# A third home for the transposed probabilities, and a new order of the small work in a causal attention and mixture-of-experts block

## The chip, the cores and the metric

One core of one Trainium2 chip. The metric is the device time of one execution in microseconds, here of the only core that runs. The engines of the core are TensorE (PE in the profile, PEld for its weight loads), VectorE (DVE), ScalarE (ACT), GpSimd (POOL) and SyncE (SP), each with its own instruction stream; they wait for each other by semaphores only.

## The reference

Eight sequences of 512 tokens of width 128 go through one transformer block, with all arithmetic in float32:

```
x = x + attn(layernorm(x))          # 8 heads, one shared key and value head, causal
x = x + moe(layernorm(x))           # 9 experts, 2 per token
attn: q = xn @ Wq + bq + pe;  k = xn @ Wk + bk + pe;  v = xn @ Wv + bv
      p = softmax(mask(q k^T / sqrt(128)));  out = (p v) @ Wo
moe:  top 2 of softmax(x @ Wr), weights rescaled to sum 1
      sum over both experts of w * ((silu(x Wg) * (x Wu)) @ Wd)
```

## The kernel before

The work is done sequence by sequence (a batch, b = 0 to 7), and in a batch head by head (a step, s = 0 to 7). Batches 0 and 7 are written out; batches 1 to 6 are three passes of a loop whose body holds two of them. Each engine has its own function `body`, an order written out by hand. Nothing is scheduled at run time.

To keep float32 accuracy with fast matmuls, an operand is split in a rounded part and a remainder, and a product is three matmuls (`pairs`, lines 521, 522 and 525). The values are multiplied by the output weights ahead of the attention (`values`), so that a head's result is summed over all heads in one bank, o_bank.

In step s TensorE does, in this order: the scores of head s, in four rows of 128 queries, each as wide as the causal mask leaves (`scores`; row 0 is line 597); at some steps a block of values; the transposes of the probabilities of head s-1 (`transposes`, line 623), in three groups j = 0, 1, 2 of four, three and three 128x128 blocks; the attention products of head s-2 (`attend`, lines 643 to 651), part 0 between the second and the third group; more values; at some steps a piece of the previous batch's routing (`residual`, `normed`, `logits`, `ranks`) or the next batch's input; and the queries of head s+2.

VectorE adds the bias to the queries of head s+1 (`queries`, line 1092), masks the four score rows and takes their maxima (`masked`, line 1104, semaphore dve_negs), takes the reciprocals of the row sums (`inverse`, line 1111, dve_ri), and takes the remainders of the transposed probabilities of head s-1 (`weights_rest`, line 1116, dve_pTl). In between lie, at fixed steps, moments and normalisations of the next batch's input and the previous batch's second layer norm (`moments`, `norm_in`, `norm_mid`), its routing choice (`choose`) and, in step 7, the placing of its tokens (`place`).

ScalarE takes the exponentials of the four rows with their sums (`exps`, line 904), copies the three transposed groups of head s-1 out of their banks (`evacuate`, line 918, act_pT), copies values, and scales the fourth row by its reciprocal (`normalise`, line 911). GpSimd splits the queries of head s+1 (`query_parts`, lines 419 and 421), scales the first three rows (`normalise`, line 428, pool_pn), and in steps 0 to 2 sends out the previous batches' tokens by eight indirect DMAs (`dispatch`, line 406); it also computes the reciprocal deviations (`rstds`, line 395). In batches 0 and 1 it splits the expert weights instead.

The score rows 0 and 1 share bank 0, row 2 has bank 1, row 3 bank 2. The transposed groups take banks 3 and 4 in turn, ten 128x128 blocks a head in three groups, so that group 2 of a head goes to the bank that group 0 of the same head has just left. Groups 0 and 1 are free once ScalarE's copy and VectorE's remainder are done; group 2 has no remainder.

```
t_bank = [bank[3], bank[4]]
if j == 0: pe.wait_ge(pool_pn, ...)            # rows 0 to 2 scaled
elif j == 1: pe.wait_ge(act_pT, 24 * b + 3 * h)
else: pe.wait_ge(dve_pTl, 16 * b + 2 * h + (1 if j == 2 else 0))
last = pe.transpose(t_bank[(3 * h + j) % 2][...], pr[...], ident)
```

After the last batch follow 72 tiles of 128 token rows through the experts, in groups of eight (line 496 sends the results, lines 809 and 820 are TensorE's), and a final sum.

Of the kernel before, what the change touches and what calls it, by code (L numbers as in the profile page):

```python
# [35 lines left out]
B, T, D = 8, 512, 128  # L36
# [78 lines left out]
def block_kernel(nc, x, wq, bq, wkv, bkv, wo, wr, wg, wu, wd, consts, dest, positions, out):  # L115
    ctx = ExitStack()
    with ctx:
# [130 lines left out]
        s_bank = [bank[0][:, 0:128], bank[0][:, 128:384], bank[1][:, 0:384], bank[2][:, 0:512]]  # L248
        t_bank = [bank[3], bank[4]]
        o_bank = bank[5]  # L250
# [140 lines left out]
        def _(pool):  # L391
# [32 lines left out]
            def normalise(b, h):  # L424
                pool.wait_ge(dve_ri, 16 * b + 2 * h + 1)
                for qt in range(QT - 1):
                    p = pr[:, h % 2, PR[qt]:PR[qt + 1]]
                    pool.tensor_tensor(p, p, rinv[:, h % 2, qt:qt + 1].broadcast_to((128, (qt + 1) * 128)),  # L428
                                       ALU.mult).then_inc(pool_pn, 1)
# [9 lines left out]
            def body(b, last):  # L439
                early = isinstance(b, int) and b < 2  # L440
                for s in range(H):
                    if s < H - 1:
                        query_parts(b, s + 1)
                    elif not last:
                        query_parts(b + 1, 0)
                    if not early and s < 3:
                        dispatch(b - 2, 3 * s, min(3 * s + 3, SCATTERS))
                    if early and b == 0 and s > 0:
                        split_expert(s - 1)
                    if early and b == 1 and s < 2:  # L450
                        split_expert(H - 1 + s)
                    if s == 2 and not last:
                        rstds(b + 1, 0)
                    if s == 3 and not (early and b == 0):
                        rstds(b - 1, 1)
                    if s == 3 and not early:
                        release(b - 2)
                    normalise(b, s)

# [57 lines left out]
        def _(pe):  # L517
# [69 lines left out]
            def scores(b, h, qt, odd):  # L587


                w = (qt + 1) * 128  # L590
                if qt == 0:
                    if not (isinstance(b, int) and b == 0 and h == 0):

                        pe.wait_ge(dve_negs, 32 * b + 4 * h)
                    pe.wait_ge(dve_q, 8 * b + h + 1)

                    ins = pe.matmul(s_bank[0], qT_in[:, h % 2, 0:128], kT_in[:, odd, 0:w], start=True, stop=True)
                else:
                    if qt == 1:
                        pe.wait_ge(pool_ql, 8 * b + h + 1)  # L600
                        if h == 0:
                            pe.wait_ge(dve_kl, b + 1)
                    ins = pairs(s_bank[qt], [q[:, h % 2, qt * 128:w] for q in qT],
                                [k[:, odd, 0:w] for k in kT])
                ins.then_inc(pe_s, 1)

            def transposes(b, h, j):
# [4 lines left out]

                if first and j < 2:
                    pe.wait_ge(dve_wlo, 4)
                elif j == 1:
                    pe.wait_ge(act_pT, 24 * b + 3 * h)
                else:
                    pe.wait_ge(dve_pTl, 16 * b + 2 * h + (1 if j == 2 else 0))
                blocks = [(kt, qt) for kt in ((0,), (1,), (2, 3))[j] for qt in range(kt, QT)]
                for n, (kt, qt) in enumerate(blocks):  # L620
                    if (kt, qt) == (0, QT - 1):
                        pe.wait_ge(act_pn, 8 * b + h + 1)
                    last = pe.transpose(t_bank[(3 * h + j) % 2][:, n * 128:(n + 1) * 128],  # L623
                                        pr[:, h % 2, PR[qt] + kt * 128:PR[qt] + (kt + 1) * 128], ident)
# [230 lines left out]
            pe.wait_ge(ld_moe, LD_MOE)  # L855
            pe.wait_ge(pool_gu, E)
            m_transpose(0, 0)
            attend(B - 1, H - 1, 0)
# [14 lines left out]
        def _(act):  # L873
# [34 lines left out]
            def normalise(b, h):  # L908
                act.wait_ge(dve_ri, 16 * b + 2 * h + 2)
                p = pr[:, h % 2, PR[QT - 1]:PR[QT]]  # L910
                act.activation(p, p, ACT.Copy, scale=rinv[:, h % 2, QT - 1:QT]).then_inc(act_pn, 1)

            def evacuate(b, h, j):
# [3 lines left out]
                dst = (pTh[:, h % 2, 0:512], pTh[:, h % 2, 512:896], pT23[:, h % 2, :])[j]  # L917
                act.copy(dst, t_bank[(3 * h + j) % 2][:, 0:(512, 384, 384)[j]]).then_inc(act_pT, 1)  # L918

# [9 lines left out]
            def body(b, first, last, odd):  # L929
                for s in range(H):  # L930
# [10 lines left out]
                    exps(b, s, 0)  # L941
                    exps(b, s, 1)
                    if s in (0, 1, 3, 4, 5):
                        values(b, {0: 0, 1: 2, 3: 4, 4: 6, 5: 7}[s])
                    if has_one:
                        evacuate(*one, 0)
                    exps(b, s, 2)
                    if has_one:
                        evacuate(*one, 1)
                    if s == H - 1 and not last:  # L950
                        project_k(b + 1, 1 - odd)
                    exps(b, s, 3)
                    if has_one:
# [74 lines left out]
        def _(dve):  # L1028
# [79 lines left out]

            def inverse(b, h, q0, q1):
                dve.wait_ge(act_p, 32 * b + 4 * h + q1)  # L1110
                dve.reciprocal(rinv[:, h % 2, q0:q1], rsum[:, h % 2, q0:q1]).then_inc(dve_ri, 1)  # L1111

            def weights_rest(b, h, j):
                dve.wait_ge(act_pT, 24 * b + 3 * h + j + 1)
                at, n = ((0, 512), (512, 384))[j]
                dve.tensor_tensor(pTl[:, h % 2, at:at + n], t_bank[(3 * h + j) % 2][:, 0:n],  # L1116
                                  pTh[:, h % 2, at:at + n].bitcast(F32), ALU.subtract).then_inc(dve_pTl, 1)
# [151 lines left out]
            def body(b, first, last, odd):  # L1269
                at = count["n"]  # L1270
                for s in range(H):
# [6 lines left out]
                    for qt in range(QT):  # L1278
                        masked(b, s, qt)
                    if s in (0, 1, 3, 4):  # L1280
                        values(b, {0: 0, 1: 2, 3: 4, 4: 6}[s])
                    if s == H - 1 and not last:
                        keys(b + 1, 1 - odd)
                        queries(b + 1, 0)
                    if has_one:
                        weights_rest(*one, 0)
                    inverse(b, s, 0, 3)
                    if has_one:
                        weights_rest(*one, 1)
                    if s == H - 1 and not last:  # L1290
                        key_rest(b + 1, 1 - odd)
                    inverse(b, s, 3, 4)
                    if first:
                        if s == 0:
                            loaded()
                        if s == H - 1:
                            destinations()
                    if not last:
                        if s == 1:
                            moments(b + 1, 0, stats, mv)  # L1300
                        if s == 4:
                            norm_in(b + 1)
                    if not first:
                        if s == 2:
                            residual(b - 1)
                            moments(b - 1, 1, stats2, mv2)
                        if s == 3:
                            norm_mid(b - 1)
                        if s == 6:
                            choose(b - 1, 0)  # L1310
                            choose(b - 1, 1)
                        if last and s == 0:
# [135 lines left out]
```

## Time and profile before

| | |
|---|---|
| median of three runs | 692.11 us (692.0 to 694.83) |
| profiled execution | 692.43 us, span 690.5 us, granted TensorE clock 0.975 |
| TensorE busy | 605.9 us, 88% |
| VectorE busy | 503.1 us, 73% |
| GpSimd busy | 414.5 us, 60% |
| ScalarE busy | 400.2 us, 58% |

The attention of the eight batches takes the first 500 us or so, the experts the rest. TensorE's busy time is modelled with overlapping matmuls, so the share says how little it idles and not how near it is to its peak. Idle time is put down to what the profile shows ending it.

### The profile page before, as it was taken

Reading aid. Unit: us, or ns where it says so; the run is one execution under the profiler, and the core shown is the slowest. Engines: PE = TensorE matmul, PEld = TensorE weight load, DVE = VectorE, ACT = ScalarE, POOL = GpSimd, SP = SyncE. Lnnn points to the kernel's source line nnn. Section 1 sums busy time; section 2 is a strip of 40 time slices with the busy share of each in tenths; the row PEclk is TensorE's granted clock in tenths of the full one; section 3 lists DMA queues with packets and bytes.
Section 4 is the critical chain, followed back from the end, with each engine's and each line's share of the span. In section 5 each row is a group of like instructions: output and inputs, shape, how many; then the busy total and the mean of one; then the engine's idle time right before and its main releaser. Section 6 shows DMA issues by size and latency. Waiting matters only on the chain.

```text
span 690.5 us, 14178 instructions
## 1 busy us (share of the span) xinstructions
PE 605.9 (88%) x3851; PEld 531.7 (77%) x3852; DVE 503.1 (73%) x1576; ACT 400.2 (58%) x1095; POOL 414.5 (60%) x503
## 2 busy tenths in 40 slices
PE   7899999889878989997898989898899899999950
PEld 6778887778767867775787777777789899999950
DVE  5877787777768787885878787877768655555636
ACT  3777766766565756764665766675554344444420
POOL 4998954785477549646854874684464744444430
PEclk9999999999999999999999999999999999999995
DMA  9211400000000000000000000001012322222229
GB/s 274 64 58 43 116 1 1 13 20 2 2 24 8 0 5 27 0 0 14 20 0 0 24 8 0 13 20 31 1 51 74 86 70 61 61 61 61 63 68 332
DMA packets 34860, 30.78 MB, mean 45 GB/s; under 512 B 4880, under 2 KB 31216, under 8 KB 34800
## 3 DMA queue, kind: packets, MB, share of 16 engines
q1 hardware_dynamic: 30160, 20.51, 10.7%
q0 software_dynamic: 4352, 8.99, 3.8%
q10 hardware_dynamic: 288, 0.66, 0.3%
q8 instruction: 17, 0.28, 0.2%
q14 instruction: 43, 0.35, 0.2%
HBM read 17.93 MB, written 12.21 MB: 44 GB/s over the span
## 4 chain that ended last, share of the span: by engine, by line
PE 50%; DVE 14%; POOL 12%; issue 11%; ACT 7%; DMA 3%; SPq 1%; DVEq 0%; ACTq 0%; POOLq 0%
PE bank L521 8%; PE bank L522 7%; PE bank L525 7%; PE bank L623 6%; PE bank L820 6%; POOL xs_dram L406 4%; ACT pr L904 4%; PE bank L809 3%; POOL pr L428 3%; PE bank L649 2%; POOL qT L421 2%; DVE pTl L1116 2%; ACT pTh L918 2%; DMA wd_sb<-y_dram 1%; PE bank L643 1%
## 5 line engine op out<-in xcount | busy, mean ns | idle before, releaser
L904 ACT ACTIVATE pr<-pr,nmax 128x128 f32<-128x128 f32 (+3 forms) x256 | 144.0, 563 | 134.7 <-DVE nmax L1104 134.5
L428 POOL TENSOR_TENSOR pr<-pr,rinv 128x128 f32<-128x128 f32 (+2 forms) x192 | 116.3, 636 | 32.1 <-DVE rinv L1111 31.4
L623 PE MATMUL bank<-cst,pr 128*128 128x128 f32 x640 | 94.9, 279 | 34.9 <-DVE pTl L1116 28.6
L623 PEld LDWEIGHTS bank<-cst,pr 128*128 128x128 f32 x640 | 71.8, 141 | 61.6 <-DVE pTl L1116 43.5
L496 POOL DMA_INDIRECT y_dram<-pr,wgu_in x72 | 69.2, 962 | 76.3 <-ACT pr L998 71.8
L1104 DVE CUSTOM_DVE_ANT_0 pr<-bank,cst 128x128 f32<-128x128 f32 (+3 forms) x256 | 112.4, 484 | 3.6 <-PE bank L525 1.3
L419 POOL CAST qT<-qT_in 128x512 fp32r<-128x512 f32 x64 | 39.7, 621 | 115.3 <-DVE qT_in L1092 115.1
L1116 DVE TENSOR_TENSOR pTl<-bank,pTh 128x512 fp32r<-128x512 f32 (+1 forms) x128 | 79.5, 622 | 26.2 <-ACT pTh L918 23.1
L421 POOL TENSOR_TENSOR qT<-qT_in,qT 128x512 fp32r<-128x512 f32 x64 | 82.4, 1288 | 5.1
L918 ACT CAST pTh<-bank 128x512 fp32r<-128x512 f32 (+1 forms) x128 | 67.5, 528 | 16.8 <-PE bank L623 16.8
L1092 DVE SCALAR_TENSOR_TENSOR qT_in<-bank,bq_sb,pe_sb 128x512 f32<-128x512 f32 x64 | 47.6, 744 | 37.4 <-PE bank L525 31.0
L406 POOL DMA_INDIRECT xs_dram<-payload,slot x64 | 63.4, 990 | 18.5 <-issue 16.4
L998 ACT ACTIVATE pr<-bank,wgu_in 128x128 f32<-128x128 f32 x72 | 26.5, 368 | 77.7 <-PE bank L820 77.7
L521 PE MATMUL bank<-kT,qT 128*128 128x256 f32 (+2 forms) x192 | 70.6, 368 | 0.8 <-POOL qT L421 0.8
L522 PE MATMUL bank<-kT,qT 128*128 128x256 f32 (+2 forms) x192 | 65.3, 340 | 0.0
L525 PE MATMUL bank<-kT,qT 128*128 128x256 f32 (+2 forms) x192 | 65.1, 339 | 0.0
L820 PE MATMUL bank<-wd_sb,pr 128*128 x432 | 60.4, 276 | 0.7 <-ACT pr L998 0.7
L521 PE MATMUL bank<-wgu_sb,xsT 128*128 x144 | 53.9, 374 | 1.6 <-issue 1.6
L820 PEld LDWEIGHTS bank<-wd_sb,pr 128*128 128x128 f32 x432 | 54.2, 193 | 0.9 <-issue 0.8
L1359 DVE TENSOR_TENSOR pr<-pT,bank 128x352 f32<-128x352 f32 x72 | 37.4, 520 | 23.4 <-ACT pT L992 17.3
L643 PE MATMUL bank<-pTh,vwh 128*128 128x512 f32 (+1 forms) x128 | 52.4, 410 | 0.0
L904 ACT ACTIVATION_READ_ACCUMULATOR pr<-pr,nmax 128x1 f32 x256 | 49.1, 192 | 0.0
(175 smaller groups left out, 1537.1 us busy)
## 6 DMA issues: line engine op xcount, KB each, us to landing
wgu_in<-xs_dram SPq DMA_DIRECT2D x72, 65.0 KB
x_all<-L_attn_x SPq DMA_DIRECT2D x8, 256.0 KB, 5.4
out<-x_all SPq DMA_DIRECT2D x8, 256.0 KB, 6.5
wgu_in<-L_ffn_Wg SPq DMA_DIRECT2D x9, 176.0 KB, 2.3
wgu_in<-L_ffn_Wu SPq DMA_DIRECT2D x9, 176.0 KB, 2.5
wd_sb<-L_ffn_Wd SPq DMA_DIRECT2D x2, 576.0 KB, 5.9
y_dram<-pr,wgu_in POOLq DMA_INDIRECT x72
xs_dram<-payload,slot POOLq DMA_INDIRECT x64, 2.3
```

The costliest lines, as they stand in the source:

```text
L406: pool.indirect_dma_start(xs_dram[:, :], bass.IndirectOffsetOnAxis(ap=slot[:, k, t:t + 1], axis=0), payload[:, t, k, :], None).then_inc(xs ...
L421: pool.tensor_tensor(qT[1][:, h % 2, :], qT_in[:, h % 2, :], qT[0][:, h % 2, :].bitcast(F32), ALU.subtract).then_inc(pool_ql, 1)
L428: pool.tensor_tensor(p, p, rinv[:, h % 2, qt:qt + 1].broadcast_to((128, (qt + 1) * 128)), ALU.mult).then_inc(pool_pn, 1)
L521: pe.matmul(out, w[0], x[0], start=True, stop=False)
L522: pe.matmul(out, w[1], x[0], start=False, stop=False)
L525: return pe.matmul(out, w[0], x[1], start=False, stop=True)
L623: last = pe.transpose(t_bank[(3 * h + j) % 2][:, n * 128:(n + 1) * 128], pr[:, h % 2, PR[qt] + kt * 128:PR[qt] + (kt + 1) * 128], ident)
L820: last = pe.matmul(bank[7][:, 0:D], hidT[:, i % 2, c * 128:(c + 1) * 128], wd_flat[:, bass.ds(e * (IC * D) + c * D, D)], start=(c == 0), s ...
L904: act.activation(p, p, ACT.Exp, bias=nmax[:, h % 2, qt:qt + 1], scale=-1.0, accum_out=rsum[:, h % 2, qt:qt + 1]).then_inc(act_p, 1)
L918: act.copy(dst, t_bank[(3 * h + j) % 2][:, 0:(512, 384, 384)[j]]).then_inc(act_pT, 1)
L1104: dve.tensor_tensor_reduce(out=pr[:, h % 2, PR[qt]:PR[qt + 1]], in0=s_bank[qt], in1=cst[:, C_MASK + T - w:C_MASK + T], scale=-SCALE, scala ...
L1116: dve.tensor_tensor(pTl[:, h % 2, at:at + n], t_bank[(3 * h + j) % 2][:, 0:n], pTh[:, h % 2, at:at + n].bitcast(F32), ALU.subtract).then_i ...
```

## The change

The third group of transposes gets a bank of its own, bank 0, which it shares with score rows 0 and 1: it waits until VectorE has masked both, and the next head's row 0 waits until ScalarE has copied the group out. The last head's group, which is followed by the experts' first transpose in bank 0, gets a wait of the same kind there.

ScalarE takes all four exponentials ahead of the three copies; the value copy stands ahead of the fourth. VectorE takes one reciprocal a head instead of two, behind the fourth row; values come ahead of it and both remainders behind it. The moments, `norm_in`, `norm_mid` and `choose` move ahead of the reciprocal; the previous batch's second moments go from step 2 to step 3, `norm_mid` from 3 to 4, `norm_in` from 4 to 5. GpSimd scales after two scatters of a step instead of three, and computes the reciprocal deviations after the scaling.

```diff
-        t_bank = [bank[3], bank[4]]
+        t_bank = [bank[3], bank[4], bank[0]]
...
             def normalise(b, h):
-                pool.wait_ge(dve_ri, 16 * b + 2 * h + 1)
+                pool.wait_ge(dve_ri, 8 * b + h + 1)
...
                     if not early and s < 3:
-                        dispatch(b - 2, 3 * s, min(3 * s + 3, SCATTERS))
+                        dispatch(b - 2, 3 * s, 3 * s + 2)
...
+                    if s == 3 and not early:
+                        release(b - 2)
+                    normalise(b, s)
+                    if not early and s < 2:
+                        dispatch(b - 2, 3 * s + 2, 3 * s + 3)
                     if s == 2 and not last:
                         rstds(b + 1, 0)
                     if s == 3 and not (early and b == 0):
                         rstds(b - 1, 1)
-                    if s == 3 and not early:
-                        release(b - 2)
-                    normalise(b, s)
...
                         pe.wait_ge(dve_negs, 32 * b + 4 * h)
+                    if not (isinstance(b, int) and b == 0 and h < 2):
+
+                        pe.wait_ge(act_pT, 24 * b + 3 * h - 3)
...
-                if first and j < 2:
+                if j == 2:
+                    if isinstance(b, int) and (b, h) == (B - 1, H - 1):
+                        pe.wait_ge(dve_negs, 4 * H * B)
+                    else:
+                        pe.wait_ge(dve_negs, 32 * b + 4 * h + 6)
+                elif first:
                     pe.wait_ge(dve_wlo, 4)
-                elif j == 1:
-                    pe.wait_ge(act_pT, 24 * b + 3 * h)
                 else:
-                    pe.wait_ge(dve_pTl, 16 * b + 2 * h + (1 if j == 2 else 0))
+                    pe.wait_ge(dve_pTl, 16 * b + 2 * h - 1 + j)
...
+            pe.wait_ge(act_pT, 3 * H * B)
             m_transpose(0, 0)
...
                     exps(b, s, 0)
                     exps(b, s, 1)
+                    exps(b, s, 2)
                     if s in (0, 1, 3, 4, 5):
                         values(b, {0: 0, 1: 2, 3: 4, 4: 6, 5: 7}[s])
+                    exps(b, s, 3)
                     if has_one:
                         evacuate(*one, 0)
-                    exps(b, s, 2)
-                    if has_one:
                         evacuate(*one, 1)
                     if s == H - 1 and not last:
                         project_k(b + 1, 1 - odd)
-                    exps(b, s, 3)
                     if has_one:
                         evacuate(*one, 2)
                     normalise(b, s)
...
-            def inverse(b, h, q0, q1):
-                dve.wait_ge(act_p, 32 * b + 4 * h + q1)
-                dve.reciprocal(rinv[:, h % 2, q0:q1], rsum[:, h % 2, q0:q1]).then_inc(dve_ri, 1)
+            def inverse(b, h):
+                dve.wait_ge(act_p, 32 * b + 4 * h + 4)
+                dve.reciprocal(rinv[:, h % 2, :], rsum[:, h % 2, :]).then_inc(dve_ri, 1)
...
-                    if s in (0, 1, 3, 4):
-                        values(b, {0: 0, 1: 2, 3: 4, 4: 6}[s])
                     if s == H - 1 and not last:
                         keys(b + 1, 1 - odd)
                         queries(b + 1, 0)
+                    if not last:
+                        if s == 1:
+                            moments(b + 1, 0, stats, mv)
+                        if s == 5:
+                            norm_in(b + 1)
+                    if not first:
+                        if s == 3:
+                            moments(b - 1, 1, stats2, mv2)
+                        if s == 4:
+                            norm_mid(b - 1)
+                        if s == 6:
+                            choose(b - 1, 0)
+                            choose(b - 1, 1)
+                    if s in (0, 1, 3, 4):
+                        values(b, {0: 0, 1: 2, 3: 4, 4: 6}[s])
+                    inverse(b, s)
                     if has_one:
                         weights_rest(*one, 0)
-                    inverse(b, s, 0, 3)
-                    if has_one:
                         weights_rest(*one, 1)
                     if s == H - 1 and not last:
                         key_rest(b + 1, 1 - odd)
-                    inverse(b, s, 3, 4)
```

## Rows read from the trace of the kernel before

**Rows 1.** The page, part 4: the chain that ended last, by engine.

```profile
PE 50%; DVE 14%; POOL 12%; issue 11%; ACT 7%; DMA 3%; SPq 1%; DVEq 0%; ACTq 0%; POOLq 0%
```

**Rows 2.** Stretches: length, busy PE PEld DVE ACT POOL, clock, DMA share, GB/s.

```profile
249.05:309.56 60.51, 54.81 (x328) 46.25 (x327) 48.56 (x163) 40.36 (x110) 39.63 (x51) 1.00 0.03 9
309.56:374.20 64.64, 56.31 (x329) 47.54 (x328) 49.28 (x164) 40.15 (x110) 39.77 (x51) 0.97 0.03 9
13.80:65.70 51.90, 47.56 (x276) 40.29 (x275) 40.69 (x126) 37.08 (x104) 47.45 (x56) 1.00 0.26 76
435.90:498.20 62.30, 55.12 (x324) 47.25 (x323) 47.53 (x172) 39.61 (x109) 38.07 (x50) 0.97 0.07 18
...
321.54:324.80 3.26, 3.26 (x12) 2.69 (x11) 0.43 (x2) 1.42 (x3) 2.94 (x5) 0.51 0.14 46
```

**Rows 3.** Waits from 249.05 to 309.56: total us, times, longest.

```profile
PE bank L623 <- DVE pTl L1116: 2.4, 2, 1.4
...
PE bank L623 <- POOL pr L428: 1.0, 2, 0.7
```

**Rows 4.** Timeline, TensorE: start, length, instruction, idle before and its releaser.

```profile
250.19 0.38 PE L597 MATMUL bank<-kT_in,qT_in 128*128 128x128 f32 x2
...
253.17 0.47 PE L521 MATMUL bank<-wvo_sb,xnT 128*128 128x512 f32 x1 [0.92 <-DVEq L1181]
...
257.05 0.55 PE L623 MATMUL bank<-cst,pr 128*128 128x128 f32 x3 [0.95 <-DVE pTl L1116]
...
280.05 0.55 PE L623 MATMUL bank<-cst,pr 128*128 128x128 f32 x3 [1.42 <-DVE pTl L1116]
...
282.48 0.38 PE L597 MATMUL bank<-kT_in,qT_in 128*128 128x128 f32 x2
...
289.31 0.38 PE L597 MATMUL bank<-kT_in,qT_in 128*128 128x128 f32 x2
...
305.30 0.47 PE L521 MATMUL bank<-xnT,wk_sb 128*128 128x512 f32 x1 [1.26 <-DVE xnT L1068]
...
320.58 0.55 PE L623 MATMUL bank<-cst,pr 128*128 128x128 f32 x3 [3.87 <-DVE pTl L1116]
```

**Rows 5.** Timeline, ScalarE, step 5 of the same batch.

```profile
290.75 0.40 ACT L904 ACTIVATE pr<-pr,nmax 128x128 f32<-128x128 f32 x1 [1.35 <-DVE nmax L1104]
...
291.15 0.49 ACT L904 ACTIVATE pr<-pr,nmax 128x256 f32<-128x256 f32 x1
...
292.48 0.59 ACT L918 CAST pTh<-bank 128x512 fp32r<-128x512 f32 x1
292.95 0.63 ACT L904 ACTIVATE pr<-pr,nmax 128x384 f32<-128x384 f32 x1
...
293.92 0.74 ACT L904 ACTIVATE pr<-pr,nmax 128x512 f32<-128x512 f32 x1
...
294.64 0.48 ACT L918 COPY pT<-bank 128x384 f32<-128x384 f32 x1
```

**Rows 6.** Timeline, GpSimd and VectorE, the same batch.

```profile
254.15 0.61 POOL L419 CAST qT<-qT_in 128x512 fp32r<-128x512 f32 x1 [2.24 <-DVE qT_in L1092]
...
266.65 0.17 DVE L1053 TENSOR_SCALAR veps<-mv 128x4 f32<-128x4 f32 x1
...
273.51 1.04 POOL L395 TENSOR_TENSOR rstd<-veps,half 128x4 f32<-128x4 f32 x1
...
273.92 0.87 DVE L1046 BATCH_NORM_STATS2 stats<-x_all 128x6 f32 x4
...
274.54 1.75 POOL L428 TENSOR_TENSOR pr<-pr,rinv 128x128 f32<-128x128 f32 x3
275.35 0.97 DVE L1053 TENSOR_SCALAR veps<-mv 128x4 f32<-128x4 f32 x1
...
301.29 0.17 DVE L1147 COPY lg<-bank 128x36 f32<-128x36 f32 x1
...
304.39 0.15 DVE L1159 TENSOR_TENSOR gap<-top 128x4 f32<-128x4 f32 x1
```

More of the change, by code:

```diff
@@ L622, in transposes @@
                         pe.wait_ge(act_pn, 8 * b + h + 1)
-                    last = pe.transpose(t_bank[(3 * h + j) % 2][:, n * 128:(n + 1) * 128],
+                    last = pe.transpose(t_bank[j][:, n * 128:(n + 1) * 128],
                                         pr[:, h % 2, PR[qt] + kt * 128:PR[qt] + (kt + 1) * 128], ident)
@@ L908, in normalise @@
             def normalise(b, h):
-                act.wait_ge(dve_ri, 16 * b + 2 * h + 2)
+                act.wait_ge(dve_ri, 8 * b + h + 1)
                 p = pr[:, h % 2, PR[QT - 1]:PR[QT]]
@@ L917, in evacuate @@
                 dst = (pTh[:, h % 2, 0:512], pTh[:, h % 2, 512:896], pT23[:, h % 2, :])[j]
-                act.copy(dst, t_bank[(3 * h + j) % 2][:, 0:(512, 384, 384)[j]]).then_inc(act_pT, 1)
+                act.copy(dst, t_bank[j][:, 0:(512, 384, 384)[j]]).then_inc(act_pT, 1)
             def normed(b):
@@ L1115, in weights_rest @@
                 at, n = ((0, 512), (512, 384))[j]
-                dve.tensor_tensor(pTl[:, h % 2, at:at + n], t_bank[(3 * h + j) % 2][:, 0:n],
+                dve.tensor_tensor(pTl[:, h % 2, at:at + n], t_bank[j][:, 0:n],
                                   pTh[:, h % 2, at:at + n].bitcast(F32), ALU.subtract).then_inc(dve_pTl, 1)
@@ L1297, in body @@
                             destinations()
[L1298 to L1302, printed above, removed]
                     if not first:
@@ L1305, in body @@
                             residual(b - 1)
[L1306 to L1311, printed above, removed]
                         if last and s == 0:
```

## The prediction

> **What bounds the kernel now.** I read the page's busy shares and chain first, then busy time by stretches of one batch, then the waits inside one batch, then the timeline of that batch. TensorE is busy for 88% of the span (table above) and holds half of the chain that ended last [rows 1]. So nothing is gained but by closing TensorE's gaps, and the shares don't say where they are. The stretches do: a batch in the middle takes 60.51 us, TensorE busy for 54.81 of them; a batch entered through the loop's back edge takes 64.64 with 56.31 busy [rows 2]. The difference, 5.7 us a batch, is idle. The waits of the middle batch put 2.4 us of it, in two pieces, on the third group of transposes waiting for the remainders (dve_pTl), and 1.0, in two pieces, on the first group waiting for GpSimd's scaling [rows 3]. The timeline shows where: 0.92 at the values after the slots are placed, 0.95 and 1.42 at the third transposes of heads' steps 0 and 3, 1.26 at the key projection of step 7 [rows 4]. A step without a wait takes what TensorE's work takes: 6.83 us from 282.48 to 289.31 [rows 4]. The six waits sum to 0.92 + 0.95 + 1.42 + 1.26 + 1.0 = 5.55, which is the 5.7 within rounding.
>
> **The change, part by part** (s is the head's step; times in us after a batch's first score matmul, at 250.19 in rows 4).
>
> Third group to bank 0. Its wait for dve_pTl goes: 0.95 and 1.42 in the middle batch. It now waits for the masks of score rows 0 and 1. Those are VectorE's first work of the step, done about 1.6 after the scores start, and the group stands about 5 into the step, so this wait costs nothing. What it adds is a wait at the next scores: bank 0 has to be copied out by ScalarE (act_pT). Behind that wait stands all of TensorE. When is the copy over? In step 5 the scores start at 289.31 [rows 4] and the first exponential at 290.75, 1.4 later. The four take 0.40 + 0.49 + 0.63 + 0.74 = 2.3. A value copy adds about 0.5. Then come three copies, which follow each other at 0.48 at most, 1.4 [rows 5]. That is 1.4 + 2.3 + 0.5 + 1.4 = 5.6 after the scores start, 5.1 without a value copy. TensorE's own work in a step with a value copy is 6.8 and more, in the shortest step (6, neither values nor queries, each three matmuls and 0.7) about 5.4. I cost it at nothing, with a cover of 0.3 to 1.2; once that is gone each tenth is paid in every step.
>
> Exponentials first, one reciprocal. ScalarE has the same instructions in another order, VectorE one small one less (64 in all, about 0.1 each). GpSimd's scaling can start when all four exponentials are done instead of three: later by up to 0.7. Its cover is the whole next score block, 1.9 and more. The chain from VectorE's query bias to the end of its remainders grows to about 0.7 + 0.3 + 2.3 + 0.5 + 0.6 + 0.7 + 0.6 = 5.7, still under 6.8.
>
> Work ahead of the reciprocal. The moments, the two normalisations and the routing choice move from after the remainders to beside the exponentials, where VectorE has nothing due. The routing choice runs from 301.29 to 304.54 (its last instruction 304.39 + 0.15) [rows 6] and VectorE then starts the remainder of the normalised input, which TensorE's key projection awaits: 1.26 [rows 4]. After the move the choice ends some 2.3 sooner, but one reciprocal and both remainders (1.4) now come behind it, and ScalarE's scaling of head 6 has to precede its copy of xnT. I get this wait at 0.65. With step 7 earlier, the slots are placed earlier too, since that rests on ScalarE's last exponential of the gap and 1.8 us of small VectorE work: its wait falls from 0.92 to about 0.2. The second moments leave step 2 for step 3; in step 2 they held up the next query bias until 276.3 (the variance instruction, 275.35 + 0.97) [rows 6], and with it masks, exponentials and the third group of step 3. In step 3 VectorE then has 0.7 + 1.7 + 1.6 to 2.4 (moments, below) + 0.7 + 0.2 + 1.25 = 6.1 to 6.9 against TensorE's 7.1: just covered.
>
> GpSimd. From 254.15 to 276.29 (274.54 + 1.75) it never rests: three query splits, eight scatters, three scalings and a 1.04 rstd [rows 6], and TensorE's first group waits for it twice, 1.0 together [rows 3]. The scalings now stand ahead of the third scatter of steps 0 and 1 and ahead of the rstd. In order of time the last scaling (step 2) comes only 1.04 sooner, because the scatters moved behind one scaling are still ahead of the next. The queue moved past is GpSimd's own; the query split behind the moved scatter comes 0 later than before, since the sum is the same. TensorE, relieved of 0.7 + 0.95 before that, comes to this scaling sooner than GpSimd: I keep 0.6 of wait in step 3.
>
> The moved blocks meet GpSimd. The same tiny instruction on the variance took 0.17 alone and 0.97 beside GpSimd's scaling, so the block of moments, 273.92 to 276.32 here, takes 2.4 or, without the 0.8, 1.6 [rows 6]. By the Trainium skill, SBUF — State Buffer, section Who interferes with whom, VectorE and GpSimd share one pair of ports that is locked for a whole instruction, so the later one blocks; by that rule the moved blocks would block against the query splits (1.29 each) where they used to block against scalings. On the rule's account each of three blocks a batch could lose one such instruction, 3.9 us, and the gain would nearly vanish; by the row it is 0.8 a block.
>
> Sum for a middle batch: 5.55 goes, 0.65 + 0.2 + 0.6 = 1.45 stays, net 4.1. From this I take 0.7 for one stretch of 0.8 in step 1 or 3 and hand-overs that I rounded away: 3.4. Bounds: 4.1 above; below, 1.9, if steps 0 and 3 give back their third-group gain to a later reciprocal.
>
> Batches after a back edge (two). TensorE idles 3.87 there, waiting for the remainders behind VectorE's late start of the loop body [rows 4]. Now the third group waits only for the masks, 1.7 sooner, but the second values of the step wait for VectorE about as long in sum, so this gives little. After that idle time the granted clock was 0.51 for 3.3 us (the 1.2 GHz level) [rows 2], costing the difference of the busy times, 56.31 - 54.81 = 1.5. Idle time in two shorter pieces may keep the clock; I take half, 0.7: 4.1 each. Bounds 1.9 and 5.6.
>
> Batch 0 takes 51.90 with GpSimd busy for 47.45 [rows 2]; its expert splits aren't touched, and values(0) is copied one exponential later there (0.6 lost in step 0): 0.7 gained, bounds -0.5 and 2. Batch 1 still has two splits: 3.0. The last batch (62.30, TensorE busy 55.12) [rows 2] has table work on VectorE in step 3, onto which the second moments now fall, taken off step 2: 2.0, bounds 0 and 4. At the end the attention of the last head waits for the remainders anyway: 0.3. The expert stage is unchanged and starts earlier by the whole.
>
> Total: 0.7 + 3.0 + 3 x 3.4 (batches 2, 4, 6) + 2 x 4.1 (3, 5) + 2.0 + 0.3 = 24.4. The profiled execution took 692.43, span 690.5; 692.4 - 24.4 = 668. It stood 0.3 above the median of 692.11, which rounds away.
>
> **The rivals.**
> (a) The gains of steps 0 to 3 end at GpSimd: the late reciprocal and its unbroken queue set the first group of transposes. For it: 22.1 us without rest in three steps. Against: it is 7.4 a step, little over TensorE's 7.1. Then a batch gains 1.04 (rstd) and step 7's 0.6 + 0.2, about 1.8; seven batches, 12 us: 680.
> (b) The moved blocks stall against GpSimd's query splits, whole instructions at a time. For it: 0.97 against 0.17. Against: in the masks, beside the same splits now, no such stretch. Three blocks by 1.29 less the cover of about 0.5 in steps 3 to 5: 2.3 back of 3.4 a batch, so 16 back of 24: 684.
> (c) Slower: bank 0 closes a ring. Scores wait for ScalarE's third copy, which stands behind the fourth exponential; where ScalarE's scaling waits for a reciprocal that itself waits behind moments or choice, the next step's exponentials start late, and so does the next copy. It decides from the point at which the copy ends later than TensorE's step is long, 5.4 to 7.1 against my 5.1 to 5.6; to lose over all it must add more than 5.5 a batch. With copies ending at 7.7 in each of eight steps a batch takes 61.9, 1.4 more; seven of them: 702. Against: ScalarE is busy only 40 of 60 us.
> (d) The third group's wait was only the visible one, and another as long stands right behind it each time (scores behind the queries' bias): 692.
>
> **How the numbers follow.** Forecast 0.66, (a) 0.12, (b) 0.08, (c) 0.08, (d) 0.06. Its own range is 661 to 677. For 8 in 10 I go up to 689, over (a) and (b), leaving out (c), (d) and a little below 660. A measurement of this kernel tells about 0.5%, 3.5 us, from no change. Faster is the forecast, (a) and (b), 0.86; same is (d), 0.06; slower is (c), 0.08.
>
> **What would show it.** The middle batch's period should fall from 60.5 to about 57, TensorE's busy time in it staying at 54.8. The wait of L623's third group for pTl should be absent; a wait of the first score matmul for ScalarE's copy of the third group must not appear, or (c) holds. The key projection's wait should be half. A wait of the first group for GpSimd should remain in step 3 alone; in steps 0 to 3 all over, (a) holds. The variance instruction at 0.97 in most batches, or moments over 2.4, means (b). Wrong would be a period above 58.7 or below 56.

## The result, and the profile after

The kernel after takes 658.47 us (657.99 to 663.08, four runs) against 693.47 for the kernel before on the same chip: ratio 0.951 [0.946, 0.956]. Beside the later experiments it took 658.46, ratio 0.953 [0.950, 0.956]. That is 35 us less by the medians, where 24.4 were forecast. The direction was right, and most of the places. The size was not: 658.5 lies below 660, the lower end of the range. The profiled execution took 658.74, span 656.8, so 33.7 of the span have gone, and it is these that have to be found.

The page after, parts 1 and 4, answering [rows 1] and the table of before:

```profile
span 656.8 us, 14080 instructions
...
PE 598.0 (91%) x3851; PEld 533.6 (81%) x3852; DVE 488.2 (74%) x1512; ACT 399.5 (61%) x1095; POOL 413.4 (63%) x503
...
PE 55%; DVE 14%; POOL 12%; issue 10%; DMA 3%; ACT 3%; SPq 2%; DVEq 0%; POOLq 0%; ACTq 0%
```

TensorE has the same 3851 matmuls. ScalarE's part of the chain is down from 7% to 3%. Next the stretches that answer [rows 2]: batch 3 (behind a back edge), batch 4, batch 5 (behind the next back edge) and the last batch to just behind the first expert transpose.

```profile
176.72:236.12 59.40, 55.32 (x328) 48.11 (x327) 46.67 (x155) 40.20 (x110) 39.50 (x51) 0.97 0.03 10
...
235.00:290.90 55.90, 53.99 (x329) 46.81 (x328) 46.27 (x155) 40.33 (x110) 39.54 (x51) 1.00 0.03 10
290.90:349.70 58.80, 54.19 (x329) 46.70 (x328) 46.51 (x155) 40.30 (x110) 39.50 (x51) 1.00 0.03 10
...
406.74:468.00 61.26, 56.46 (x341) 48.53 (x340) 48.98 (x168) 41.43 (x113) 40.66 (x53) 1.00 0.08 20
```

The length of batch 4 is down from 60.51 to 55.90, of batch 5 from 64.64 to 58.80. The idle part of batch 4 is down from 5.70 to 1.91, and TensorE's busy time in it from 54.81 to 53.99, where the prediction had it staying at 54.8. The clock column of batch 5 has gone from 0.97 to 1.00. That of batch 3 is at 0.97, as it was in the kernel before. The longest wait of TensorE's matmuls in batch 4, at the key projection, then TensorE's timeline in it, answering [rows 3] and [rows 4]:

```profile
PE bank L524 <- DVE xnT L1077: 0.8, 1, 0.8
...
238.47 0.47 PE L524 MATMUL bank<-wvo_sb,xnT 128*128 128x512 f32 x1 [0.29 <-DVEq L1190]
...
253.22 0.98 PE L632 MATMUL bank<-cst,pr 128*128 128x128 f32 x7 [0.21 <-POOL pr L429]
...
260.59 0.98 PE L632 MATMUL bank<-cst,pr 128*128 128x128 f32 x7 [0.55 <-POOL pr L429]
...
265.02 0.38 PE L603 MATMUL bank<-kT_in,qT_in 128*128 128x128 f32 x2
271.62 0.38 PE L603 MATMUL bank<-kT_in,qT_in 128*128 128x128 f32 x2
278.68 0.38 PE L603 MATMUL bank<-kT_in,qT_in 128*128 128x128 f32 x2
283.87 0.39 PE L603 MATMUL bank<-kT_in,qT_in 128*128 128x128 f32 x2
...
283.11 0.49 ACT L928 COPY pT<-bank 128x384 f32<-128x384 f32 x1
```

No third group waits any more in this batch, and no score matmul waits for ScalarE's copy out of bank 0. In step 6, the shortest, that copy (the last line) ends at 283.60, 0.27 before the next scores. But step 4 is 6.60 long (265.02 to 271.62) where it was 6.83, though before no wait of TensorE stood in it. Steps 5 and 6 are 7.06 and 5.19.

From the first score matmuls of all 64 steps, the batches in both traces (us from a batch's first score matmul to the next one's; the last one to the first expert transpose):

```
batch        0      1      2      3      4      5      6      7
before    51.96  58.54  60.56  65.35  60.52  64.63  60.54  64.86
after     50.65  55.58  55.96  59.40  55.90  58.80  55.92  60.04
gain       1.31   2.96   4.60   5.95   4.62   5.83   4.62   4.82
forecast   0.7    3.0    3.4    4.1    3.4    4.1    3.4    2.0
```

The start-up ahead of batch 0 took 0.75 more in this execution, and the stretch from the first expert transpose on 0.26 more. The gains sum to 34.7, less 1.0 gives the 33.7.

### The profile page after: what moved, and what is told of

It reads as the page before. It is cut to its first block, busy times and chain, and to the rows that moved or that the text cites. A ratio compares the mean times of both kernels' runs of the same rounds, so it can differ in the third digit from the quotient of the medians.

```text
span 656.8 us, 14080 instructions
## 1 busy us (share of the span) xinstructions
PE 598.0 (91%) x3851; PEld 533.6 (81%) x3852; DVE 488.2 (74%) x1512; ACT 399.5 (61%) x1095; POOL 413.4 (63%) x503
## 4 chain that ended last, share of the span: by engine, by line
PE 55%; DVE 14%; POOL 12%; issue 10%; DMA 3%; ACT 3%; SPq 2%; DVEq 0%; POOLq 0%; ACTq 0%
PE bank L524 9%; PE bank L525 8%; PE bank L528 8%; PE bank L829 6%; PE bank L632 6%; POOL xs_dram L407 6%; POOL pr L429 4%; PE bank L818 3%; DVE pr L1113 2%; PE bank L652 2%; PE bank L653 2%; PE bank L658 2%; PE bank L654 2%; DVE qT_in L1101 2%; ACT pr L914 1%
## 5 line engine op out<-in xcount | busy, mean ns | idle before, releaser
L914 ACT ACTIVATE pr<-pr,nmax 128x128 f32<-128x128 f32 (+3 forms) x256 | 141.9, 555 | 105.9 <-DVE nmax L1113 105.5
L1113 DVE CUSTOM_DVE_ANT_0 pr<-bank,cst 128x128 f32<-128x128 f32 (+3 forms) x256 | 113.9, 488 | 3.3 <-PE bank L528 1.2
L632 PE MATMUL bank<-cst,pr 128*128 128x128 f32 x640 | 91.4, 274 | 9.5 <-POOL pr L429 6.5
L632 PEld LDWEIGHTS bank<-cst,pr 128*128 128x128 f32 x640 | 75.9, 141 | 24.4 <-issue 8.8
L1125 DVE TENSOR_TENSOR pTl<-bank,pTh 128x512 fp32r<-128x512 f32 (+1 forms) x128 | 72.9, 610 | 9.5 <-ACT pTh L928 9.5
L928 ACT CAST pTh<-bank 128x512 fp32r<-128x512 f32 (+1 forms) x128 | 60.3, 522 | 2.4 <-PE bank L632 2.4
L921 ACT ACTIVATE pr<-pr,rinv 128x512 f32<-128x512 f32 x64 | 46.6, 728 | 9.7 <-DVE rinv L1120 9.7
```

The lines of the kernel that those rows point to most:

```text
L632: last = pe.transpose(t_bank[j][:, n * 128:(n + 1) * 128], pr[:, h % 2, PR[qt] + kt * 128:PR[qt] + (kt + 1) * 128], ident)
L914: act.activation(p, p, ACT.Exp, bias=nmax[:, h % 2, qt:qt + 1], scale=-1.0, accum_out=rsum[:, h % 2, qt:qt + 1]).then_inc(act_p, 1)
L1113: dve.tensor_tensor_reduce(out=pr[:, h % 2, PR[qt]:PR[qt + 1]], in0=s_bank[qt], in1=cst[:, C_MASK + T - w:C_MASK + T], scale=-SCALE, scala ...
L1125: dve.tensor_tensor(pTl[:, h % 2, at:at + n], t_bank[j][:, 0:n], pTh[:, h % 2, at:at + n].bitcast(F32), ALU.subtract).then_inc(dve_pTl, 1)
```

## The experiments

Ratios are against the kernel before, measured beside each on the same chip, 690.4 to 694.7 us in all of them. "Batch 4" is the middle batch without a back edge, "step" a head's step as above.

**Either half alone.** First the bank alone: three homes and their waits, with all orders as they were.

```diff
+        t_bank = [bank[3], bank[4], bank[0]]
+                        pe.wait_ge(act_pT, 24 * b + 3 * h - 3)      # ahead of score row 0
+                        pe.wait_ge(dve_negs, 32 * b + 4 * h + 6)    # ahead of group 2
```

> The kernel before with bank 0 for the third group and its waits, and every order as it was. Theory A (the bank is the larger part: TensorE's third group waited in every step, also where only its weight load shows it): the third-group waits go in all eight steps, about 2.4 + 0.7 us in a middle batch, the batches after a back edge keep the full clock, the choice and the late moments stay: steps 4, 5 and 6 shrink from 6.83, 7.16 and 5.60 to 6.60, 7.05 and 5.20 us, all in all 665 to 670 us. Theory B (the orders are the larger part, the bank alone meets the next wait behind it): steps 4 to 6 keep their lengths, 682 to 688 us.

It took 677.93, ratio 0.978 [0.976, 0.980], between the two theories. From its batch 4, TensorE's waits for GpSimd, and waits of the weight loads of the scores:

```profile
254.95 0.98 PE L629 MATMUL bank<-cst,pr 128*128 128x128 f32 x7 [0.77 <-POOL pr L428]
262.35 0.98 PE L629 MATMUL bank<-cst,pr 128*128 128x128 f32 x7 [1.02 <-POOL pr L428]
269.52 0.98 PE L629 MATMUL bank<-cst,pr 128*128 128x128 f32 x7 [0.36 <-POOL pr L428]
...
243.24 0.30 PEld L600 LDWEIGHTS bank<-kT_in,qT_in 128*128 128x128 f32 x2 [0.18 <-ACT pT L925]
...
273.84 0.47 ACT L925 COPY pT<-bank 128x384 f32<-128x384 f32 x1
...
274.38 0.30 PEld L600 LDWEIGHTS bank<-kT_in,qT_in 128*128 128x128 f32 x2 [0.60 <-issue]
```

The 2.4 us of third-group waits are gone and batch 4 is only 1.5 shorter (59.05), because the wait for GpSimd's scaling grew from 1.0 to 2.15: rival (a) of the prediction is what the bank meets when it comes alone. The score row's wait for the copy is the ring of rival (c), and here it exists: 0.18 in step 0, and 0.60 in step 4, which is put down to "issue", though the load starts 0.07 after the copy out of bank 0 ended (273.84 + 0.47). Of what steps 4 to 6 lost, step 4 lost 0.16 and step 5 0.08 to the bank, step 6 nothing.

Then the orders alone, with two banks and the old waits.

```diff
-        t_bank = [bank[3], bank[4], bank[0]]
+        t_bank = [bank[3], bank[4]]
```

> The kernel after with two banks as before and the old waits, all orders new. Theory A (bank and order belong together): the first remainder now comes behind four exponentials, about 5.5 us after the scores start, against a third group that stands at 4.0 to 4.7, so it waits about 1 us in each step: 700 to 725 us, slower than before. Theory B (the orders carry the gain): 670 to 680 us.

It took 728.33, ratio 1.053 [1.048, 1.057]: theory A. In its batch 4 the third group waits in seven of eight steps, 9.5 us together. The two longest:

```profile
277.78 0.55 PE L626 MATMUL bank<-cst,pr 128*128 128x128 f32 x3 [2.12 <-DVE pTl L1118]
...
325.93 0.55 PE L626 MATMUL bank<-cst,pr 128*128 128x128 f32 x3 [2.54 <-DVE pTl L1118]
```

Orders alone cost 5.3%, the bank alone gains 2.2%, both gain 4.9%. The parts don't add up; the bank is what allows the orders.

**Each order taken back from the kernel after.** First VectorE's blocks, back behind the remainders and in their old steps.

```diff
-                        if s == 1: moments(b + 1, 0, ...)      # ahead of inverse(b, s)
-                        if s == 5: norm_in(b + 1)
-                        if s == 3: moments(b - 1, 1, ...)
-                        if s == 4: norm_mid(b - 1)
-                        if s == 6: choose(b - 1, 0); choose(b - 1, 1)
+                        # the same calls behind weights_rest, at s = 1, 4, 2, 3, 6
```

> The kernel after, with VectorE's moments, the two normalisations and the choice back behind the remainders and in their old steps. Theory A: the query bias of step 3 is late again and the key projection waits 1.2 instead of 0.8 us, step 3 is about 8.5 instead of 7.6: 1.5 to 2.5 us a batch, 669 to 675 us. Theory B (with the bank in place the blocks have room anywhere): 658 to 661 us.

It took 684.89, ratio 0.987 [0.986, 0.989], slower than either theory has it: of the orders, this is the costly one. In its batch 4:

```profile
273.06 0.50 PE L524 MATMUL bank<-wvo_sb,xnT 128*128 128x512 f32 x1 [0.43 <-DVE vwl L1095]
...
281.32 0.66 PE L677 MATMUL bank<-cst,payload 128*128 128x128 f32 x4 [1.14 <-DVE vwl L1095]
...
295.30 0.63 PE L546 MATMUL bank<-cst,xn 128*128 128x128 f32 x4 [0.68 <-DVE lg L1156]
```

A block behind the remainders now stands behind four exponentials and then delays all of the next step. Step 4 is 8.02 long instead of 6.60. The third of these waits is one that the prediction doesn't have: the next input's transposes (L546) share a bank with the routing logits and wait until the choice has copied them out. The next two runs put the choice and the second moments back alone and cost 7.4 and 4.5 us. The rest of the 26 us lies with the first moments and the two normalisations, or with the blocks together; these weren't tried alone.

The choice alone put back:

```diff
-                        if s == 6: choose(b - 1, 0); choose(b - 1, 1)      # ahead of inverse(b, s)
+                        if s == 6: choose(b - 1, 0); choose(b - 1, 1)      # behind weights_rest
```

> The kernel after with the routing choice alone back behind the remainders of step 6. Theory A (the choice holds up TensorE twice: the next input's transposes, which wait for its first copy out of the shared bank, and the key projection): step 6 goes from 5.2 back to 5.6 us or more and step 7 grows by 0.2 to 0.5; 663 to 667 us. Theory B (only the key projection): step 6 stays at 5.2, 660 to 662 us.

It took 665.86, ratio 0.963 [0.961, 0.965]: theory A, more than expected in step 6 (6.07 instead of 5.20), as expected in step 7 (8.35 instead of 8.16). So moving the choice is worth 1.1 us a batch, and most of it lies at the input transposes.

The second moments alone put back:

```diff
-                        if s == 3: moments(b - 1, 1, stats2, mv2)      # ahead of inverse(b, s)
+                        if s == 2: moments(b - 1, 1, stats2, mv2)      # behind residual(b - 1)
```

> The kernel after with the second moments alone back in step 2, behind the residual. Theory A (they hold up the query bias of step 3 and so masks, exponentials and GpSimd's scaling): step 3 or 4 grows by 0.5 to 1 us in each batch, 662 to 666 us. Theory B (with the bank free nothing waits for it, and step 3 gets lighter): 656 to 659 us.

663.0, ratio 0.958 [0.956, 0.960]: theory A. Step 3 of batch 4 is 8.36 instead of 7.63, and its other steps keep their lengths.

ScalarE's order taken back, with one reciprocal a head kept:

```diff
                     exps(b, s, 1)
-                    exps(b, s, 2)
...
-                    exps(b, s, 3)
                         evacuate(*one, 0)
+                    exps(b, s, 2)
                         evacuate(*one, 1)
+                    exps(b, s, 3)
                         evacuate(*one, 2)
```

> The kernel after, with ScalarE's order as before (two exponentials, first copy, third, second copy, fourth, third copy), still with one reciprocal a head. Theory A (with a bank of its own the third group is insensitive to it): the reciprocal comes about 0.8 us later, under the cover of the next scores except where GpSimd is unbroken: 659 to 663 us. Theory B (exponentials first are needed): 668 to 675 us.

670.74, ratio 0.968 [0.966, 0.970]. The time fell to theory B, the place to neither. Batch 4 is 56.92, 1.0 longer, all of it in step 0, at one wait:

```profile
243.52 0.36 PE L524 MATMUL bank<-kT,qT 128*128 128x256 f32 x1 [1.12 <-DVE kT L1088]
```

It is the key remainder at the end of step 7 on VectorE, behind the later reciprocal. The other 7 us or so lie in batches 0, 1 and 7 (53.39 and 58.32 for the first two, instead of 50.65 and 55.58). In step 1 of batch 0 TensorE waits 3.11 for the values, where the kernel after waits 1.27, and in step 0 of batch 1 it waits 2.04 for the key remainder. What delays these is not shown.

GpSimd's order taken back:

```diff
-                        dispatch(b - 2, 3 * s, 3 * s + 2)
+                        dispatch(b - 2, 3 * s, min(3 * s + 3, SCATTERS))
+                    # rstds and release ahead of normalise(b, s), as before
```

> The kernel after with GpSimd's order as before (three scatters and the reciprocal deviations ahead of the scaling). Theory A (GpSimd's unbroken queue sets steps 1 to 3 once the bank is free): TensorE's wait for its scaling goes from 0.8 to about 2 us in a middle batch, 664 to 667 us. Theory B (the scaling is hidden beside the scores either way): 658 to 660 us.

663.1, ratio 0.958 [0.956, 0.961], just under theory A's range. The wait for the scaling in batch 4 is 2.0 instead of 0.8:

```profile
248.69 0.98 PE L630 MATMUL bank<-cst,pr 128*128 128x128 f32 x7 [0.60 <-POOL pr L429]
256.10 0.98 PE L630 MATMUL bank<-cst,pr 128*128 128x128 f32 x7 [1.02 <-POOL pr L429]
263.27 0.98 PE L630 MATMUL bank<-cst,pr 128*128 128x128 f32 x7 [0.36 <-POOL pr L429]
```

**The clock.** The two batches behind a back edge gained 5.9, the middle ones 4.6. To see whether the clock is the rest, the third group of step 0 waits for remainders again. It is a stronger wait than the old one: for both remainders of the head, where the kernel before waited for the first.

```diff
+                    if h == H - 1 and not (isinstance(b, int) and b == B - 1):
+                        pe.wait_ge(dve_pTl, 16 * b + 2 * h + 2)
```

> The kernel after, where the third group of step 0 also waits for the same head's remainders, as it did before in effect. Theory A (the long idle stretch behind a back edge costs a second time, by the clock): the granted clock falls to about half for some 3 us behind it in batches 3 and 5, these two grow by about 1.5 us more than the others; 673 to 682 us in all. Theory B (the clock has nothing to do with that wait): all batches from 1 on grow alike, by 2 to 2.5 us, granted clock 1.0 throughout.

672.06, ratio 0.972 [0.967, 0.976], just under theory A's range. The clock does fall behind the back edge, and the batches don't grow alike (1.2 to 3.1 us), so theory B is out; but the fall isn't bound to the back edge either. Step 0 of batches 2 and 4 in this trace:

```profile
121.74:133.44 11.70, 8.82 (x41) 7.16 (x40) 6.39 (x22) 5.26 (x15) 8.45 (x11) 0.85 0.06 19
241.88:252.18 10.30, 7.42 (x42) 5.99 (x40) 6.55 (x23) 5.26 (x15) 7.95 (x11) 1.00 0.04 14
```

TensorE does the same work in both, with the same wait at the third group (2.60 and 2.59), and in batch 2 the granted clock falls to the 1.2 GHz level behind it and 1.40 us are lost. The kernel with the choice put back shows the same behind the back edge. Its steps 0 of batches 3 and 5, with the waits in each:

```profile
178.28:189.02 10.74, 7.65 (x42) 6.03 (x40) 6.54 (x23) 4.39 (x14) 5.58 (x7) 1.00 0.03 8
295.21:307.20 11.99, 8.85 (x41) 6.94 (x40) 6.62 (x23) 5.14 (x15) 6.77 (x10) 0.88 0.04 13
...
185.04 0.55 PE L632 MATMUL bank<-cst,pr 128*128 128x128 f32 x3 [1.48 <-DVE nmax L1113]
187.50 0.51 PE L524 MATMUL bank<-wvo_sb,xnT 128*128 128x512 f32 x1 [1.26 <-DVE vwl L1095]
...
302.01 0.55 PE L632 MATMUL bank<-cst,pr 128*128 128x128 f32 x3 [1.53 <-DVE nmax L1113]
...
304.48 0.80 PE L524 MATMUL bank<-wvo_sb,xnT 128*128 128x512 f32 x1 [1.26 <-DVE vwl L1095]
```

The same two waits once keep the full clock and once not, at a price of 1.25 us. The kernel after does it too. Step 0 of its batches 3 and 5 in the profiled execution, and of batch 3 in the execution that was profiled beside the later experiments:

```profile
176.72:188.57 11.85, 8.81 (x42) 6.92 (x40) 6.63 (x23) 5.13 (x15) 6.72 (x10) 0.89 0.04 14
292.02:302.66 10.64, 7.64 (x42) 6.03 (x41) 6.54 (x23) 4.38 (x14) 5.57 (x7) 1.00 0.02 9
...
176.56:187.26 10.70, 7.63 (x41) 6.03 (x40) 6.52 (x23) 4.37 (x14) 5.55 (x7) 1.00 0.03 9
```

So batch 3 lost its clock in the first execution and kept it in the second, at 1.15 us, and batch 5 kept it in both. Seven of the profiled executions, two of the kernel after and those of the kernels with the blocks, the choice, the moments, GpSimd's order or the scatters changed, have the same two waits in step 0 (1.38 to 1.63, then 1.26 or 1.27). Of their fourteen batches behind a back edge, four fell to the lower level; in the one trace of the kernel before both did. What decides isn't settled by these runs.

**What is still to be had.** Two small moves, each alone and together, beside the kernel after as yardstick.

> The kernel after once more, beside the three that follow on the same chip, as their yardstick: 656 to 660 us, ratio 0.950 to 0.953.

658.46, ratio 0.953 [0.950, 0.956], as expected.

```diff
+                    if s == H - 2 and not last: project_x(b + 1)      # ScalarE, ahead of normalise(b, s)
+                    if s == H - 2 and not last: x_rest(b + 1)         # VectorE, behind inverse(b, s)
```

> The kernel after, with ScalarE's copy of the next input's transpose ahead of its scaling in step 6, and VectorE's remainder of it ahead of the two remainders there. Theory A (what is left of step 7's wait, 0.8 us at the key projection, is only the order behind the choice): that wait goes, and half of it or more shows, as the masks of step 7 come later: 653 to 656 us. Theory B (VectorE's chain through steps 6 and 7 to the placing sets the period, whatever its order): 657 to 660 us.

658.61, ratio 0.951 [0.949, 0.953]: theory B. Step 7 falls from 8.15 to 7.13 and step 0 rises from 7.73 to 8.71; the wait has moved to the key remainder:

```profile
235.74 0.36 PE L524 MATMUL bank<-kT,qT 128*128 128x256 f32 x1 [0.85 <-DVE kT L1087]
```

```diff
-                        dispatch(b - 2, 3 * s, 3 * s + 2)
+                        dispatch(b - 2, 3 * s, (2, 4, 7)[s])
                     normalise(b, s)
-                    if not early and s < 2: dispatch(b - 2, 3 * s + 2, 3 * s + 3)
+                    if not early and s < 3: dispatch(b - 2, (2, 4, 7)[s], (3, 6, 8)[s])
```

> The kernel after, with one scatter of step 1 and one of step 2 moved behind the scaling. Theory A (GpSimd's queue is still what TensorE waits for, 0.2 us in step 2 and 0.55 in step 3 of a middle batch): both waits go, 0.6 to 0.8 us in each of six batches, 653 to 655 us. Theory B (VectorE's moments in step 3 are as late as GpSimd): 657 to 659 us.

657.0, ratio 0.950 [0.948, 0.953]. In the trace both waits for GpSimd are gone, as in theory A, and batch 4 is 55.16 instead of 55.90: steps 2 and 3 fall by 1.20, and step 4 rises from 6.60 to 7.05, with a new wait of 0.22 for VectorE's remainder of the values. In the time it can't be told from the kernel after.

> Both changes together. Theory A for both, and independent since they lie in different steps: 649 to 653 us. If one of them gives nothing: 653 to 657 us.

656.19, ratio 0.949 [0.947, 0.952], where one of the two giving nothing was written down as 653 to 657. It is the lowest median of all, 2.3 us under the kernel after beside it, but their intervals overlap, so I don't call it faster.

## Why the prediction was wrong in size

**The places, point by point.** The third-group waits went, as said. The score row's new wait costs nothing in the kernel after, as said; with the bank alone and ScalarE's old order it shows (0.18 to 0.60). The waits that stay in batch 4 were forecast as 0.65 at the key projection, 0.2 at the placing and 0.6 at GpSimd in step 3; they are 0.79, 0.29 and 0.21 + 0.55. Batch 1 was forecast at 3.0 and gained 2.96. But the middle batch's period, 55.90, lies below the 56 under which the prediction called itself wrong. The missing 9.3 us lie in these terms of the sum:

1. "From this I take 0.7 for one stretch of 0.8 in step 1 or 3 and hand-overs that I rounded away: 3.4." The three middle batches gained 4.60 to 4.62 each, 3.6 us in all beyond the forecast, of which this deduction is 2.1. TensorE's waits in steps 1 and 3 show none for the moments.
2. Even without the deduction the net was 4.1, and this is the step that failed first: "The six waits sum to 5.55, which is the 5.7 within rounding", taken together with "A step without a wait takes what TensorE's work takes". By it only idle time could go, and the busy time would stay. In batch 4 the idle time fell by 3.79, a little less than 4.1, and the busy time by 0.82. Steps 4, 5 and 6 showed no wait of TensorE's matmuls in [rows 4], yet they got 0.23, 0.10 and 0.41 shorter. Before, the weight loads waited there, and the modelled end of the matmuls ahead covered them. In the kernel before, step 6:

```profile
300.26 0.31 PEld L623 LDWEIGHTS bank<-cst,pr 128*128 128x128 f32 x3 [0.17 <-DVE pTl L1116]
300.27 0.55 PE L623 MATMUL bank<-cst,pr 128*128 128x128 f32 x3
...
301.58 0.42 PEld L543 LDWEIGHTS bank<-cst,xn 128*128 128x128 f32 x4 [0.30 <-issue]
301.61 0.63 PE L543 MATMUL bank<-cst,xn 128*128 128x128 f32 x4
...
PEld bank L623 <- DVE pTl L1116: 4.2, 7, 1.7
```

   The last line is the weight loads' own wait over batch 4: seven times and 4.2 us, where the matmuls' line in [rows 3] has two and 2.4. The second pair is the wait for the choice's first copy, put down to "issue": their first load starts 0.12 after it ended. By the experiment with the choice put back it is real: there the wait is 0.68 and step 6 is 0.87 longer. How much of the rest the third group's loads account for is less clear. With the bank alone their seven waits are gone as well, and steps 4 to 6 got only 0.24 shorter, as loads of the scores and the input transposes waited instead.
3. Batches behind a back edge were given 4.1 and gained 5.95 and 5.83, 3.6 us in all. 2.4 of it is what every middle batch gained too (points 1 and 2). The clock was sized about right: I gave it 0.7 a batch, half its price, and it came back wholly in batch 5 and hardly in batch 3. The busy times of the two lay 1.59 and 1.50 above their middle neighbour's before and lie 1.33 and 0.20 above it now, which is 1.6 us in all against 1.4. What failed is "so this gives little": the wait of the third group, 4.17 and 3.87 before, became two, as said, for the masks and for the values, but these sum to 2.69 and 2.65 and not to about as much. VectorE's late start itself is unchanged: ahead of its first work of the loop body it stands for 2.88 us before and after, put down to "issue". The waits of batch 5:

```profile
298.69 0.55 PE L632 MATMUL bank<-cst,pr 128*128 128x128 f32 x3 [1.39 <-DVE nmax L1113]
...
301.16 0.50 PE L524 MATMUL bank<-wvo_sb,xnT 128*128 128x512 f32 x1 [1.26 <-DVE vwl L1095]
```

4. The last batch and the end were given 2.3 and made 4.6. Its third group had waited 6.7 us in five pieces before, one of them of 2.0, and behind that one the granted clock was at 0.56 from 476.00 to 479.00. In the kernel after it is 1.00 over the whole stretch. The gain of 4.8 lies above even the upper of the "bounds 0 and 4"; what the sum lacked was this row:

```profile
PE bank L623 <- DVE pTl L1116: 6.7, 5, 2.0
```

   Against that stands a wait which I had costed at nothing, the experts' first transpose in bank 0 behind ScalarE's last copy:

```profile
466.78 0.30 PE L803 MATMUL bank<-cst,wgu_in 128*128 128x128 f32 x1 [0.99 <-ACT pT L928]
```

**The rivals.** (a), GpSimd as the bound, is not what happens in the kernel after (0.8 a batch), but it is in the kernel with the bank alone (2.15) and in the one with GpSimd's order as before (2.0). (c), the ring through bank 0, doesn't close. (Eight steps of 7.7 are 61.6 and not 61.9, so its price was 700 rather than 702.) (d), another wait as long right behind, is out. (b), stalls of the moved blocks against GpSimd's query splits, has its mechanism in the trace and not its sign. In batch 4 the variance instruction of step 1 ends 0.03 after the split beside it:

```profile
247.60 1.28 POOL L422 TENSOR_TENSOR qT<-qT_in,qT 128x512 fp32r<-128x512 f32 x1
248.23 0.68 DVE L1062 TENSOR_SCALAR veps<-mv 128x4 f32<-128x4 f32 x1
```

It takes 0.68 and the one of step 3 0.48, where before they took 0.17 and 0.97, the latter beside a scaling. The two normalisations and the key remainder before and after:

```profile
L1131 DVE TENSOR_SCALAR payload<-x_all,mv,rstd 128x256 f32 x24 | 11.4, 535 | 0.0
L1060 DVE TENSOR_SCALAR xn<-x_all,mv,rstd 128x128 f32 x24 | 10.7, 504 | 0.0
L1078 DVE TENSOR_TENSOR kT<-kT_in,kT 128x512 fp32r<-128x512 f32 x8 | 9.4, 1181 | 0.0
```

```profile
L1140 DVE TENSOR_SCALAR payload<-x_all,mv,rstd 128x256 f32 x24 | 8.8, 428 | 0.0
L1069 DVE TENSOR_SCALAR xn<-x_all,mv,rstd 128x128 f32 x24 | 7.1, 354 | 0.0
...
L1087 DVE TENSOR_TENSOR kT<-kT_in,kT 128x512 fp32r<-128x512 f32 x8 | 11.2, 1402 | 0.0
```

The normalisations take 0.43 and 0.35 each instead of 0.54 and 0.50. In batch 4 they began beside a scaling before; now they begin near the end of a query split, as the scaling waits for the reciprocal behind them. The key remainder, which stayed beside both, went up from 1.18 to 1.40. The rule of the Trainium skill that the prediction weighed (SBUF — State Buffer, Who interferes with whom) says that VectorE and GpSimd share a pair of ports, which the instruction that issues first holds to its end while the other is blocked. These rows agree with it. The place behind the remainders is not in itself the bad one: in the kernel with the blocks put back the normalisations take 0.41 and 0.39, for they wait there for GpSimd's later reciprocal deviations, while the variance instruction takes 0.91 in the mean (0.54 in the kernel after). What counts is which instruction of GpSimd a block meets. What this contention is worth in the kernel's time was not measured apart from the order.

## What to carry to other kernels

When the wait of an in-order engine is to be removed, add up its weight loads' waits as well as its matmuls', over every step: the steps that look full may hold a share. Take a bank and an order together where the order lengthens the wait that the bank removes; tried one at a time, the orders here would have been thrown away at 5% slower. And put small work where its engine waits anyway, as VectorE did here for the exponentials, and not at the end of the step, where it delays the first work of the next.

## What the runs showed of the hardware

The same step with the same waits gave the full granted clock in one batch and the 1.2 GHz level in another batch of the same execution, and both in the same batch of two executions, at 1.15 to 1.40 us each. A gain that rests on the clock may therefore be there in one execution and not in the next. A weight load's wait of up to 0.3 us doesn't show as idle time of the matmuls behind it. Where such waits went, steps 4 to 6 got 0.74 shorter in the kernel after, and 0.24 with the bank alone, where other loads waited in their place.
